# Attention products in one run of 130 PSUM columns, collected bank by bank, with signs and masks over 2708 rows

### What is the reference?

```python
Wh = jnp.einsum('nd,hdo->hno', x, W)
f1 = jnp.einsum('hno,ho->hn', Wh, a1)
f2 = jnp.einsum('hno,ho->hn', Wh, a2)
e = jax.nn.leaky_relu(f1[:, :, None] + f2[:, None, :], negative_slope=0.2)
e = jnp.where(adj[None, :, :] > 0, e, NEG_INF)
attention = jax.nn.softmax(e, axis=-1)
h_prime = jnp.einsum('hnm,hmo->hno', attention, Wh)
out = jax.nn.elu(h_prime)
```

### What was edited?

A matmul of the attention products writes its 130 columns as one run of a bank, with the low half right behind the high half of the same tile; before, the two halves were 256 columns apart. VectorE sums the two halves bank by bank, with eight collections for each part; before, the first six banks were taken in pairs. Signs and masks are made for the 2708 real nodes, and the 108 bytes of padding of each mask slot are set to zero once.

```diff
-TAKES = [(0, 2), (2, 2), (4, 2), (6, 1), (7, 1)]
...
-                    act.activation(signs[:, s % SRING, :], frow[h % 2][:, :], ACT.Sign,
+                    act.activation(signs[:, s % SRING, 0:N], frow[h % 2][:, 0:N], ACT.Sign,
...
+            used = N // 4
...
-                    dve.scalar_tensor_tensor(Mi[:, u % RING, :], Si[:, s, :], code[:, h, j:j + 1], Vi[:, j, :],
+                    dve.scalar_tensor_tensor(Mi[:, u % RING, 0:used], Si[:, s, 0:used], code[:, h, j:j + 1], Vi[:, j, 0:used],
...
-                    dve.scalar_tensor_tensor(Mi[:, u % RING, :], Si[:, s, :], -1, Vi[:, j, :],
+                    dve.scalar_tensor_tensor(Mi[:, u % RING, 0:used], Si[:, s, 0:used], -1, Vi[:, j, 0:used],
...
-                src = PS[:, b:b + k, :].rearrange("p b (s c) -> p b s c", s=2)[:, :, :, 0:m * OC]
-                dst = SB[:, t0:t0 + k * m, :].rearrange("p (b t) o -> p b (t o)", t=m)
-                return src, dst
+                src = PS[:, b, 0:m * 2 * OC].rearrange("p (t s c) -> p t s c", s=2, c=OC)
+                return src, SB[:, t0:t0 + m, :]
...
-                for n, (b, k) in enumerate(TAKES):
-                    taken(2 * h, n)
-                    src, dst = bank_of(b, k)
-                    dve.tensor_reduce(dst, src.rearrange("p b s c -> p b c s"), AX.X, ALU.add).then_inc(S("l_taken"), 1)
+                for b in range(NB):
+                    taken(2 * h, b)
+                    src, dst = bank_of(b)
+                    dve.tensor_reduce(dst, src.rearrange("p t s c -> p t c s"), AX.X, ALU.add).then_inc(S("l_taken"), 1)
...
-                for n in range(len(TAKES)):
+                for n in range(NB):
                     add(n, 0)
                     if n:
                         add(n - 1, 1)
-                add(len(TAKES) - 1, 1)
+                add(NB - 1, 1)
...
+            dve.memset(masks[:, :, N:NP].bitcast(i32), 0).then_inc(S("pads"), 1)
...
-                            c = (i - TB * b) * OC
-                            ins = pe.matmul(PS[:, b, :].rearrange("p (s c) -> p s c", s=2)[:, :, c:c + OC], near8[:, unit(h, part, j) % RING, i * P:(i + 1) * P],
-                                            piece[:, j],
+                            c = (i - TB * b) * 2 * OC
+                            ins = pe.matmul(PS[:, b, c:c + 2 * OC], near8[:, unit(h, part, j) % RING, i * P:(i + 1) * P],
+                                            piece[:, j].rearrange("p s c -> p (s c)"),
                                             start=j == 0 and c == 0, stop=False, skip_group_check=True)
```

More of the change, by code:

```diff
@@ L1129, in split_mask, with bank_of @@
                 if part == 0:
-                    dve.scalar_tensor_tensor(Mi[:, u % RING, :], Si[:, s, :], code[:, h, j:j + 1], Vi[:, j, :],
+                    dve.scalar_tensor_tensor(Mi[:, u % RING, 0:used], Si[:, s, 0:used], code[:, h, j:j + 1], Vi[:, j, 0:used],
                                              ALU.bitwise_and, ALU.bitwise_and).then_inc(S("l_mask"), 1)
                 else:
-                    dve.scalar_tensor_tensor(Mi[:, u % RING, :], Si[:, s, :], -1, Vi[:, j, :],
+                    dve.scalar_tensor_tensor(Mi[:, u % RING, 0:used], Si[:, s, 0:used], -1, Vi[:, j, 0:used],
                                              ALU.bitwise_xor, ALU.bitwise_and).then_inc(S("l_mask"), 1)
-            def bank_of(b, k):
+            def bank_of(b):
                 t0, m = TB * b, min(TB, NT - TB * b)
-                src = PS[:, b:b + k, :].rearrange("p b (s c) -> p b s c", s=2)[:, :, :, 0:m * OC]
-                dst = SB[:, t0:t0 + k * m, :].rearrange("p (b t) o -> p b (t o)", t=m)
-                return src, dst
+                src = PS[:, b, 0:m * 2 * OC].rearrange("p (t s c) -> p t s c", s=2, c=OC)
+                return src, SB[:, t0:t0 + m, :]
             def taken(p, n):
-                if n < len(TAKES) - 1:
-                    dve.wait_ge(S("l_bank"), (len(TAKES) - 1) * p + n + 1)
+                if n < NB - 1:
+                    dve.wait_ge(S("l_bank"), (NB - 1) * p + n + 1)
                 else:
@@ L1152, in collect_above @@
                     dve.wait_ge(S("l_pos"), h)
-                for n, (b, k) in enumerate(TAKES):
-                    taken(2 * h, n)
-                    src, dst = bank_of(b, k)
-                    dve.tensor_reduce(dst, src.rearrange("p b s c -> p b c s"), AX.X, ALU.add).then_inc(S("l_taken"), 1)
+                for b in range(NB):
+                    taken(2 * h, b)
+                    src, dst = bank_of(b)
+                    dve.tensor_reduce(dst, src.rearrange("p t s c -> p t c s"), AX.X, ALU.add).then_inc(S("l_taken"), 1)
             def scaled(h):
-                dve.wait_ge(S("l_taken"), len(TAKES) * (2 * h + 1))
+                dve.wait_ge(S("l_taken"), NB * (2 * h + 1))
                 dve.tensor_tensor(SB[:, :, :], SB[:, :, :], rho[:, h, :].unsqueeze(2).to_broadcast([P, NT, OC]), ALU.mult)\
@@ L1167, in add @@
                 def add(n, half):
-                    src, dst = bank_of(*TAKES[n])
+                    src, dst = bank_of(n)
                     if half == 0:
@@ L1171, in add @@
                     else:
-                        dve.wait_ge(S("l_part"), len(TAKES) * h + n + 1)
+                        dve.wait_ge(S("l_part"), NB * h + n + 1)
                     dve.scalar_tensor_tensor(dst, src[:, :, half, :], eguard[:, h:h + 1], dst, ALU.mult, ALU.add)\
                        .then_inc(S("l_taken" if half else "l_part"), 1)
-                for n in range(len(TAKES)):
+                for n in range(NB):
                     add(n, 0)
@@ L1178, in collect_below @@
                         add(n - 1, 1)
-                add(len(TAKES) - 1, 1)
+                add(NB - 1, 1)
             def divisors(h):
-                dve.wait_ge(S("l_taken"), len(TAKES) * (2 * h + 2))
+                dve.wait_ge(S("l_taken"), NB * (2 * h + 2))
                 dve.tensor_scalar(den[:, :].unsqueeze(2), SB[:, :, O:OC], 1e-37, None, ALU.max).then_inc(S("l_den"), 1)
@@ L1369, in attend @@
                         pe.wait_ge(S("wh_sum"), NT - 4 + (HEAD_BANKS.index(b) + 2) % 4 + 1)
-                    n = [k for k, (first, _) in enumerate(TAKES) if first == b]
-                    if js[0] == 0 and p and n:
-                        pe.wait_ge(S("l_taken"), len(TAKES) * (p - 1) + n[0] + 1)
+                    if js[0] == 0 and p:
+                        pe.wait_ge(S("l_taken"), NB * (p - 1) + b + 1)
                     for j in js:
                         for i in range(TB * b, min(TB * b + TB, NT)):
-                            c = (i - TB * b) * OC
-                            ins = pe.matmul(PS[:, b, :].rearrange("p (s c) -> p s c", s=2)[:, :, c:c + OC], near8[:, unit(h, part, j) % RING, i * P:(i + 1) * P],
-                                            piece[:, j],
+                            c = (i - TB * b) * 2 * OC
+                            ins = pe.matmul(PS[:, b, c:c + 2 * OC], near8[:, unit(h, part, j) % RING, i * P:(i + 1) * P],
+                                            piece[:, j].rearrange("p s c -> p (s c)"),
                                             start=j == 0 and c == 0, stop=False, skip_group_check=True)
@@ L1380, in attend @@
                             ins.then_inc(S("l_free"), 1)
-                    if js[-1] == NT - 1 and b + 1 in [first for first, _ in TAKES]:
+                    if js[-1] == NT - 1 and b < NB - 1:
                         ins.then_inc(S("l_bank"), 1)
```

### Where does the old version spend its time?

How to read it: one execution, slowest core, us unless ns; L and a number is a source line. 1 busy time by engine, 2 the same in 40 slices (tenths; PEclk the granted TensorE clock), 3 DMA queues, 4 the chain that set the end, 5 groups by cost and what they waited for, 6 DMA issues and landing times.

```text
span 1529.5 us, 31902 instructions
## 1 busy us (share of the span) xinstructions
PE 1408.1 (92%) x13478; PEld 943.0 (62%) x13478; DVE 1120.3 (73%) x1853; ACT 751.5 (49%) x666; POOL 13.5 (1%) x24
## 2 busy tenths in 40 slices
PE   3997767799999999999999999799999999999996
PEld 2544656544444444444444444348999999999996
DVE  3728766699633333598577777579999999999996
ACT  3744767722200000122101111297999999999970
POOL 0010000000000000000000000001000000000000
PEclk8999888889999999999999999999999999999998
DMA  2386999456430000122222233465031230330210
GB/s 89 88 261 222 308 301 272 115 131 152 117 110 27 27 27 28 42 48 48 55 69 83 82 89 102 138 198 154 2 96 36 62 96 20 78 96 9 51 39 19
DMA packets 207180, 152.66 MB, mean 100 GB/s; under 512 B 174684, under 2 KB 174882, under 8 KB 201932
## 3 DMA queue, kind: packets, MB, share of 16 engines
q1 hardware_dynamic: 206784, 148.99, 35.2%
q10 hardware_dynamic: 288, 2.10, 0.3%
HBM read 91.77 MB, written 34.05 MB: 82 GB/s over the span
## 4 chain that ended last, share of the span: by engine, by line
PE 82%; DVE 8%; DMA 6%; issue 2%; ACT 2%; POOL 0%; SPq 0%; DVEq 0%; ACTq 0%; POOLq 0%
PE PS L542 27%; PE PS L1376 27%; PE PS L474 19%; DMA arena<-arena 4%; PE PS L571 3%; DVE rows L1130 2%; PE PS L1324 1%; PE PS L1293 1%; DVE arena L1213 1%; PE PS L1339 1%; PE PS L1343 1%; PE PS L435 1%; DVE small L1208 1%; DVE small L1009 1%; ACT neigh_code L903 1%
## 5 line engine op out<-in xcount | busy, mean ns | idle before, releaser
L1376 PE MATMUL PS<-arena,rows 128*128 128x130 f16 x7744 | 461.3, 224 | 14.9 <-DVE rows L1130 14.9
L1376 PEld LDWEIGHTS PS<-arena,rows 128*128 128x128 fp8e5 x7744 | 460.0, 99 | 16.4 <-DVE rows L1130 16.2
L934 ACT ACTIVATE rows<-arena,small 128x2816 int8<-128x2816 f32 x176 | 448.1, 2628 | 13.3 <-DMA arena<-f_rows 7.0
L542 PE MATMUL PS<-rows,arena 128*128 128x512 f16 x1936 | 422.8, 380 | 5.4 <-DVE rows L362 3.4
L542 PEld LDWEIGHTS PS<-rows,arena 128*128 128x128 bf16 x1936 | 188.2, 98 | 231.5 <-DVE rows L362 3.9
L474 PE MATMUL PS<-arena 128*128 128x512 f16 x1320 | 293.5, 383 | 9.9 <-DMA arena<-arena 9.9
L474 PEld LDWEIGHTS PS<-arena 128*128 128x128 f16 x1320 | 129.5, 99 | 164.0 <-issue 16.1
L389 ACT ACTIVATE small<-small 128x1 f32<-128x1 f32 x88 | 17.6, 199 | 366.0 <-DVE small L311 366.0
L487 DVE TENSOR_SCALAR arena<-neigh_code 128x2816 bf16 (+1 forms) x44 | 71.2, 1618 | 129.6 <-PE PS L542 129.6
L1130 DVE SCALAR_TENSOR_TENSOR rows<-rows,small,neigh_code 128x704 int32<-128x704 int32 x176 | 158.7, 940 | 4.2 <-PE PS L1376 4.0
L1133 DVE SCALAR_TENSOR_TENSOR rows<-rows,neigh_code 128x704 int32<-128x704 int32 x176 | 144.5, 880 | 1.5 <-PE PS L1376 1.5
(11 more groups left out here) (163 smaller groups left out, 1075.0 us busy)
## 6 DMA issues: line engine op xcount, KB each, us to landing
rows<-in_adj SPq DMA_DIRECT2D x21, 1354.0 KB, 7.4
arena<-f_rows SPq DMA_DIRECT2D x8, 1408.0 KB, 9.8
self_rows<-arena SPq DMA_DIRECT2D x22, 256.0 KB, 3.1
arena<-self_rows SPq DMA_DIRECT2D x22, 256.0 KB, 2.6
x_rows<-rows SPq DMA_DIRECT2D x22, 256.0 KB, 2.0
h_rows<-arena SPq DMA_DIRECT2D x22, 256.0 KB, 2.0
arena<-h_rows SPq DMA_DIRECT2D x22, 256.0 KB, 2.8
arena<-x_rows SPq DMA_DIRECT2D x8, 704.0 KB, 8.0
```

What stands on the lines that cost most here:

```text
L542: ins = pe.matmul(PS[:, 6 + s, :], blk[:, s, j, :], Y[:, j, part, :], start=j == 0 and part == 0, stop=j == NT - 1 and part == 1)
L934: act.activation(signs[:, s % SRING, :], frow[h % 2][:, :], ACT.Sign, bias=nf2[:, h, j:j + 1], scale=-1.0).then_inc(S("l_sign"), 1)
L1376: ins = pe.matmul(PS[:, b, :].rearrange("p (s c) -> p s c", s=2)[:, :, c:c + OC], near8[:, unit(h, part, j) % RING, i * P:(i + 1) * P], pi ...
```

### How long did it take before?

| | |
|---|---|
| time, median of 3 runs | 1522.14 us (1519.8 to 1528.36) |
| the profiled execution | 1531.3 us |
| its span in the profile | 1529.5 us |
| TensorE matmul busy | 1408.1 us (92%) |
| VectorE busy | 1120.3 us (73%) |
| ScalarE busy | 751.5 us (49%) |
| mean granted TensorE clock | 0.963 of full speed |

### What was predicted before the run?

It took TensorE's attention-stage idle time to come from VectorE's late masks. Seven shorter waits, 3.5 to 4 us, plus 2 us of spared clock dips, from the 1522.14 us then known, gave 1516 us, between 1506 and 1528.

### Faster or slower?

New time over old: 0.9892, so faster.

The changed kernel takes 1511.18 us (median of 9 runs, 1507.2 to 1515.62); the kernel before, run beside it, 1528.36 us (9 runs, 1519.8 to 1532.17). The ratio is 0.9892 with a 95% interval of 0.9872 to 0.9912: 1.1% faster, some 16.5 us. The forecast was 1516 us, 6 less than the 1522.14 us known then; the gain is well over twice that.

The account below looks back on a forecast made before the run.

Parts of the forecast that it names:

- The two-run write shows no price: Attention matmuls on TensorE: 4.7 ns over 130 columns against 5.1 for 512-column products, so no gain expected from one run.
- The wait for the last mask shrinks from 2.13 to about 1.6 us: TensorE's wait for VectorE's masks in the attention stage: shorter by that much, seven times, 3.5 to 4 us in all.
- The added adds end where the old ones did: VectorE's bank-by-bank collection: sixteen small adds need about 5.0 us against 4.5, but begin sooner and end about as before.
- One or two dips of the clock are spared, 2 us: TensorE's clock in the attention stage: a dip loses 1.6 us; a shorter wait may spare one or two, counted as 2 us.
- ScalarE's shorter signs bring nothing: ScalarE's signs in the attention stage: shortening them gains nothing, as nothing waits for them.

### Why the prediction had the direction right and the size too small

The gain has two causes, and the larger one is the shorter signs and masks. Counted from its first matmul to the end of the span, the attention stage took 488.8 us before and 472.6 with the whole change, 16.2 less. With the signs and masks cut alone it took 479.0, 9.8 less. With the collection bank by bank as well, but the two halves of a matmul's output still apart (195 columns), it took 477.1, and one run of 130 took off the last 4.5. From the other end, the one-run write with its collection took off 4.9 us alone, and the signs and masks the other 11.2. Each figure is of one profiled execution; the medians point the same way (0.7% for signs and masks alone, 0.15% for the layout and its collection alone, 1.1% for all).

Of these terms the prediction had put the write at nothing, the waits at 3.5 to 4 us and the clock at 2 us. With the signs and masks alone the waits gave 3.5 us, as forecast, and the clock 6.4; the write and its collection then gave 6.4 more. Its largest chance, 0.46, had gone to a change within 0.5%.

**"The two-run write shows no price": wrong, and the step that failed.** At full clock a matmul of 130 columns took 58.75 ns before and 57.04 after, 13.2 us over 7744 of them. The prediction compared the 4.7 ns that such a matmul takes beyond its columns with 5.1 ns for the 512-column products, and the 5.1 came from a busy total, 422.8 us / 1936. That total holds 1.8 us of a lower clock (176 products in 39.84 us at a granted clock of 0.96) and a little more for each short stretch (44 products are busy for 9.66 us where the chain counts 9.51). The chain of the kernel before also had undisturbed stretches (start us, us, work):

```profile
794.66 9.51 PE PS L542 x44
804.46 9.51 PE PS L542 x44
```

9.51 / 44 = 216.1 ns, 2.8 over 512 columns at 2.4 GHz, while the 130-column matmul had 4.6 in its undisturbed stretches. The price was in the trace: 1.8 ns, for which 1.71 was measured. The Trainium skill, in TensorE: Matmul & The Clock Gate, under "Back-to-back issue gap", has a gap of N / 2.4 + 2.5 ns for an isolated matmul of N columns at full clock. Worked out from it as an estimate, that is 215.8 and 56.7 ns; the matmuls here run back to back and still come close, with 216.1 and, after the change, 57.04, and 58.75 stands out from it.

**Why 13.2 us of shorter matmuls became 4.5 us of shorter stage.** From the kernel with the halves 195 columns apart to the changed one only the layout differs. TensorE's waits grew from 10.2 to 14.1 us, and three dips of the clock came in, 4.9 us; the rest is the gain. The wait lies 396 matmuls into a head (1364 less 968); what these save, 0.7 us, came back almost whole in a wait 0.56 us longer.

**Why two runs cost.** It was not the break. With five runs of 26 columns a matmul took 57.04 ns, as with one run. With two runs of 65 it took 58.75, whether they lay 256, 195 or 66 columns apart, and with one run of 130 from an odd column 57.80. How the code names the operand (2 x 65 beside the two runs) was not tested apart from the output's pattern. The prices fit one of about 0.8 ns for each run that isn't made of whole pairs of columns, counted from an even one; the rule was drawn from these runs, and no further run tested it. The Trainium skill says in Advanced Engine Details and Errata, under "PSUM Cachelines", that every two consecutive elements should be contiguous, on lines of two f32 values; the runs agree. It also says there that any non-contiguous pattern slows matmuls significantly; the five runs of 26, at no price, do not.

**"The wait for the last mask shrinks from 2.13 to about 1.6 us": right for VectorE, not for the wait.** With the signs and masks cut alone it was 1.63 us, and with the bank-by-bank collection as well, but the matmul still at 58.75 ns, 1.45. A mask became 20 ns shorter (940 to 920), where 28 was reckoned. But TensorE with its shorter matmul reaches the end of a part earlier and waits again, so 2.01 us is what the changed kernel shows.

**"The added adds end where the old ones did": right.** The sixteen adds of a head, by which VectorE collects part 1, were reckoned at 5.0 us. They run in 5.34 without a wait, as VectorE's timeline in the changed kernel shows:

```profile
1199.66 5.34 DVE L1172 SCALAR_TENSOR_TENSOR arena<-PS,small,arena 128x195 f32<-128x195 f32 x16
```

They end 35.6 us after TensorE's stretch began (at 1169.41 us), where the ten adds of the kernel before ended 37.1 us after theirs (1183.50 to 1220.60), so they delay nothing; 1.0 of these 1.5 us is the shorter matmuls'.

**"One or two dips of the clock are spared, 2 us": right in number, but by luck.** Three of seven stretches have a dip in the changed kernel's profile, four before; 1.6 us. The reason given was a shorter wait, and the wait is 2.01 us still. Where it did fall to 1.6 us, with the signs and masks cut alone, all four dips were gone, 6.4 us.

**"ScalarE's shorter signs bring nothing": wrong once the matmul is shorter.** Nothing waited for them before, but ScalarE was busy for 119.32 of 119.59 us in two heads. With the new layout and its collection alone, and signs and masks left long, the matmul was as fast as in the whole change, but the kernel gained 0.15%, within its uncertainty. ScalarE was busy without a break at 59.6 us a head, VectorE waited for its exponentials (1.1 us once in two heads) and copies (0.9 us), and TensorE's waits came to 22.2 us, against 14.9 before and 14.1 in the whole change. How much of the 8.1 us between 22.2 and 14.1 belongs to the signs and how much to the masks was not separated.

### What carries over to other kernels?

Take the price of an instruction from undisturbed stretches at a single clock, not from a busy total, before you conclude that a pattern costs nothing. Weigh the parts of a change by runs that leave one out; the share that a part has in one engine's time (here 13.2 of 16.2 us for the matmul) is not what it brings (4.5 us, or 4.9 to 6.4 with its collection). Let each run of a matmul's PSUM output begin at an even f32 column and have an even count; breaks between such runs were free here. Where three engines run level, a gain on one shows only as far as the others follow, so look at who is next before reckoning the sum: ScalarE had 0.27 us to spare in two heads.

### What did the runs show of the hardware beyond that?

A dip of the granted clock came only behind the longer waits. In the kernel before, the changed one and the one with five runs of 26, 10 of the 21 stretches behind waits of 2.00 to 2.13 us have the extra 1.6 us; in the four kernels where the wait was 1.45 to 1.76 us, none of 28. With the layout and its collection alone, 5 of the 7 stretches behind waits of 2.40 to 3.57 us have a granted clock under 1.00. No run changed the wait and nothing else, so that its length decides is not shown. So cutting the signs and masks alone, which takes 0.5 us from each wait, gave 9.8 us of stage: 3.5 in the waits and 6.4 in the clock. A slower matmul (57.80 ns, one run from an odd column) gave the stage the same length as the faster one (57.04 ns), 471.9 and 472.6 us, as TensorE waited a little less and had no dip.
